# Routing raw rows in a mixture-of-experts block: where rows are normalised and weights split

**Profile.** How to read it: one execution, slowest core, us unless ns; L and a number is a source line. 1 busy time by engine, 2 the same in 40 slices (tenths; PEclk the granted TensorE clock), 3 DMA queues, 4 the chain that set the end, 5 groups by cost and what they waited for, 6 DMA issues and landing times. The chain is left out here.

```text
span 859.7 us, 21328 instructions
## 1 busy us (share of the span) xinstructions
PE 608.7 (71%) x6740; PEld 494.4 (58%) x6740; DVE 645.9 (75%) x2355; ACT 598.6 (70%) x1557; POOL 410.5 (48%) x559
## 2 busy tenths in 40 slices
PE   0065899999988899888888410059999999998000
PEld 0012778877767677667767200048888888887000
DVE  4697588899878788988897289038888888898143
ACT  0384899999988799889878450048888888887000
POOL 4001122212455324655655548718888888888300
PEclk9997799999999799989988555569999999999555
DMA  9982970000000000000001002122333333332599
GB/s 201 226 180 72 183 47 2 2 2 1 12 25 28 17 2 17 31 21 33 30 24 33 33 32 79 47 64 70 90 90 89 90 85 84 90 86 64 116 202 287
DMA packets 61778, 62.02 MB, mean 72 GB/s; under 512 B 20803, under 2 KB 51587, under 8 KB 60006
## 3 DMA queue, kind: packets, MB, share of 16 engines
q1 hardware_dynamic: 51478, 42.38, 23.4%
q0 software_dynamic: 8800, 17.98, 6.2%
q10 hardware_dynamic: 1392, 0.30, 0.3%
HBM read 36.18 MB, written 25.26 MB: 71 GB/s over the span
## 5 line engine op out<-in xcount | busy, mean ns | idle before, releaser
L783 ACT ACTIVATE L<-L,lmin 128x128 f32<-128x128 f32 x512 | 159.8, 401 | 0.2
L700 POOL DMA_INDIRECT expert_out<-yo,rows_all x142 | 139.2, 980 | 41.6 <-issue 21.4
L652 POOL DMA_INDIRECT routed<-pay,pos x128 | 135.8, 1061 | 42.3 <-issue 26.0
L631 POOL TENSOR_TENSOR og<-on,rden 128x256 f32<-128x256 f32 x64 | 39.4, 616 | 176.1 <-DVE on L1002 175.3
L875 ACT ACTIVATE hf<-S,b_sb,inv_hscale 128x256 f32<-128x256 f32 x214 | 105.2, 562 | 25.3 <-PE S L1440 25.2
L990 DVE CUSTOM_DVE_ANT_0 L<-S,biasN 128x128 f32<-128x128 f32 x512 | 115.0, 284 | 6.4 <-issue 5.8
L1237 DVE SCALAR_TENSOR_TENSOR hl<-hf,hscale,hh 128x512 f16<-128x512 f32 x142 | 106.7, 752 | 5.0
L975 DVE TENSOR_TENSOR pl<-PT,ph 128x512 f16<-128x512 f32 x128 | 84.9, 684 | 22.4 <-ACT ph L778 21.8
L620 POOL TENSOR_TENSOR xs<-x,xs 64x512 fp32r<-64x512 f32 x32 | 41.3, 1289 | 107.4 <-ACT xs L744 83.6
L1235 DVE TENSOR_SCALAR hh<-hf,hscale 128x512 f16<-128x512 f32 x142 | 73.8, 520 | 21.1 <-ACT hf L875 20.1
L1312 PEld LDWEIGHTS S<-k,q 32*128 32x128 f32 x1024 | 65.1, 194 | 34.0 <-ACT k L765 27.8
(11 more groups left out here) (232 smaller groups left out, 1721.6 us busy)
## 6 DMA issues: line engine op xcount, KB each, us to landing
rows_all<-routed SPq DMA_DIRECT2D x71, 132.0 KB
xt<-in_x SPq DMA_DIRECT2D x8, 512.0 KB, 12.5
shared<-in_L_conv_ln_w SPq DMA_DIRECT2D x8, 512.0 KB, 31.5
lnb_all<-in_L_conv_ln_b SPq DMA_DIRECT2D x8, 512.0 KB, 34.9
shared<-expert_out SPq DMA_DIRECT2D x16, 256.0 KB, 11.7
pay<-expert_out SPq DMA_DIRECT2D x16, 256.0 KB, 11.2
out<-xt SPq DMA_DIRECT2D x16, 256.0 KB, 9.3
expert_out<-yo,rows_all POOLq DMA_INDIRECT x142
```

Source lines behind the costliest of these rows:

```text
L652: pool.indirect_dma_start(routed, bass.IndirectOffsetOnAxis(ap=pos[:, slot, i:i + 1], axis=0), pay[:, i, :], None).then_inc(scattered[slot ...
L700: pool.indirect_dma_start(expert_out, bass.IndirectOffsetOnAxis(ap=row_place[t % IN_BUFS][:, k, W + 1:W + 2], axis=0), yo[t % YO_BUFS][:, ...
L783: last = nc.scalar.activation(L[p][:, h, i, :], L[p][:, h, i, :], ACT.Exp, scale=-1.0, bias=lmin[p][:, h * R + i:h * R + i + 1])
```

**Timings so far.**

| what | value |
|---|---|
| time, median of 3 runs | 862.02 us (861.38 to 864.7) |
| the profiled execution's own time | 861.51 us |
| its span in the profile | 859.7 us |
| mean granted clock of TensorE | 0.866 |
| busy: PE, DVE, ACT, POOL | 608.7, 645.9, 598.6, 410.5 us |
| GpSimd's last work for attention ends | 479.6 us |
| GpSimd's scatters after that | 48, the last issued at 561.41 us |
| first rows of the experts reach TensorE | 568.02 us |
| stretch 570 to 800 us (experts) | TensorE busy in nearly all of it |
| stretch 800 to 860 us (read back, add, store) | DMA share 0.97 |

**Computes.**

```python
x = x + attention(layernorm(x))            # 4 heads of 32, along each of the 128 rows of the image
t = x as 8192 tokens of 128 floats
n = layernorm(t)                           # over the 128 floats of a token
logits = n @ Wg + bg                       # 8 experts
w, e = top 2 of logits, softmax over the two
for each expert: h = gelu(n @ W1[e] + b1[e])      # 128 -> 512
                 out += w * (h @ W2[e] + b2[e])   # 512 -> 128
x = t + out
```

**Modification.** Rows are scattered raw, with their reciprocal deviation and shift in two of the four spare words, so `xt` becomes a view of `pay`, whose rows are 132 words long. The normalisation is done on the tiles that the experts load: one half (128 columns) by VectorE, the other by GpSimd, where it takes the place of the two memsets. The squares of the weights go to VectorE in eight pieces, in steps 3 to 6; the split goes to GpSimd (high part) and VectorE (low part) in sixteen pieces, three a step, from steps 9 and 10. Batches are of 5, 5, 3 and 3 groups, GpSimd sends up to six rows a step, the last batch takes its statistics in one step, and two waits of GpSimd's scatters are gone. The second result is read back into a buffer of its own with rows of 128 words.

```diff
-    PHASES = ((0, 3), (3, 7), (7, 10), (10, 13), (13, 16))
+    PHASES = ((0, 5), (5, 10), (10, 13), (13, 16))
+    AHEAD = 5
+    WP = E * HID // NQ
+    SQUARES, WSCALES, WPIECES = 3, 8, 3
-        xt = sb("xt", [P, HALF, W])
+        pay = sb("pay", [P, HALF, ROW])
+        xt, rstd_row, shift_row = pay[:, :, 0:W], pay[:, :, W + 2], pay[:, :, W + 3]
-        PER_STEP = 5
+        PER_STEP = 6
...
             known = sum(2 * R * (stop - first) for k, (first, stop) in enumerate(PHASES)
-                            if step_no > PHASE_READY[k] + 5)
-                done = min(known, done + PER_STEP) if step_no <= LAST + 1 else known
+                            if step_no >= PHASE_READY[k] + 5)
+                done = min(known, done + PER_STEP) if step_no <= LAST else known
...
+        def weight_pieces(s, first):
+            done = WPIECES * (s - first)
+            return range(max(0, min(done, 2 * WP)), max(0, min(done + WPIECES, 2 * WP)))
...
-                    for back, out_v in ((shared, outputs_v[0]), (pay, outputs_v[1])):
-                        sp.dma_start(back[f * C:(f + 1) * C, k, 0:W], out_v[f, :, k, :]).then_inc(y_in[c], 16)
+                    for back, out_v in ((shared, outputs_v[0]), (other_half, outputs_v[1])):
+                        sp.dma_start(back[f * C:(f + 1) * C, k, :], out_v[f, :, k, :]).then_inc(y_in[c], 16)
...
 GpSimd:
-                if slot == 0 and i % R == 0:
-                    pool.wait_ge(xn_ready, i // R + 1)
-                        if s == LAST + 2 and n == first:
-                            pool.wait_ge(totals_summed, len(PHASES))
+            def high_weight(j):
+                pool.wait_ge(hscale_ready, 1)
+                n = j // WP
+                nc.gpsimd.tensor_scalar(weight_piece(w_h, j), raw_piece(j), hscale[:, n:n + 1], None, ALU.mult).then_inc(w_high, 1)
...
+                for j in weight_pieces(s, WSCALES + 1):
+                    high_weight(j)
+                    pool.wait_ge(w_high, j + 1)
+            def normalise_second(t):
+                pool.wait_ge(rows_loaded[t % IN_BUFS], 16 * (t // IN_BUFS + 1))
+                half = rows_in[t % IN_BUFS][:, 1]
+                nc.gpsimd.tensor_scalar(half[:, 0:W], half[:, 0:W], half[:, W + 2:W + 3], half[:, W + 3:W + 4],
+                                        ALU.mult, ALU.add).then_inc(rows_second, 1)
             def pause(t):
-                nc.gpsimd.memset(placed[:], 0.0)
-                nc.gpsimd.memset(ranked[:], 0.0).then_inc(paused, 1)
-                pool.wait_ge(paused, t + 1)
+                if t + AHEAD < TILES:
+                    normalise_second(t + AHEAD)
+                    pool.wait_ge(rows_second, t + AHEAD + 1)
+                else:
+                    nc.gpsimd.memset(placed[:], 0.0).then_inc(paused, 1)
+                    pool.wait_ge(paused, t + AHEAD - TILES + 1)
+            for t in range(AHEAD):
+                normalise_second(t)
 ScalarE:
-                    last = nc.scalar.activation(pay[:, i, 0:W], xt[:, i, :], ACT.Identity, scale=rstd[:, i:i + 1],
-                                                bias=shift[:, i:i + 1])
...
-                if s == LAST - 1:
-                    square_weights()
-                if s == STEPS - 1:
-                    high_weights()
+                if k == len(PHASES) - 1:
+                    nc.scalar.activation(gelu_start[:], identity[:, 0:1], ACT.Gelu)
 VectorE:
+            def square_weight(j):
+                dve.wait_ge(ffn_in, 32)
+                chain.link(nc.vector.tensor_tensor_reduce(
+                    w_junk, raw_piece(j, 2 * NQ), raw_piece(j, 2 * NQ), scale=1.0, scalar=0.0, op0=ALU.mult, op1=ALU.add,
+                    accum_out=wsq_part[:, j // (WP // 2), j % (WP // 2):j % (WP // 2) + 1]))
+            def low_weight(j):
+                dve.wait_ge(w_high, j + 1)
+                n = j // WP
+                nc.vector.scalar_tensor_tensor(weight_piece(w_l, j), raw_piece(j), hscale[:, n:n + 1], weight_piece(w_h, j),
+                                               ALU.mult, ALU.subtract).then_inc(w_split, 1)
+            def weight_work(s, spot):
+                if SQUARES <= s < SQUARES + WP // 2 and spot < 2:
+                    square_weight(2 * (s - SQUARES) + spot)
+                if s == WSCALES - 1 and spot == 2:
+                    sum_weights()
+                for j in weight_pieces(s, WSCALES + 2)[spot:spot + 1]:
+                    low_weight(j)
...
+                closing = s == LAST - 1
+                if closing:
+                    group_statistics(fresh, 0, R)
+                    phase_variances(whole)
+                    phase_scales(whole, range(3))
...
+                if s == WSCALES:
+                    weight_scales()
+                weight_work(s, 1)
...
-            for n in range(2):
-                dve.wait_ge(w_high, n + 1)
-                nc.vector.scalar_tensor_tensor(w_l[n][:].rearrange("p e b d -> p (e b d)"),
-                                               w_raw[n][:].rearrange("p a r w -> p (a r w)"), hscale[:, n:n + 1],
-                                               w_h[n][:].rearrange("p e b d -> p (e b d)"), ALU.mult, ALU.subtract).then_inc(w_split, 1)
+            def normalise_first(t):
+                dve.wait_ge(rows_loaded[t % IN_BUFS], 16 * (t // IN_BUFS + 1))
+                half = rows_in[t % IN_BUFS][:, 0]
+                nc.vector.tensor_scalar(half[:, 0:W], half[:, 0:W], half[:, W + 2:W + 3], half[:, W + 3:W + 4],
+                                        ALU.mult, ALU.add).then_inc(rows_first, 1)
...
+                if s >= 0 and s + 3 < TILES:
+                    normalise_first(s + 3)
+            for t in range(3):
+                normalise_first(t)
 TensorE:
+                if s == WSCALES + 1:
+                    sum_squares(s - 3)
...
-                    pe.wait_ge(rows_loaded[b], 16 * (t // IN_BUFS + 1))
+                    pe.wait_ge(rows_first, t + 1)
+                    pe.wait_ge(rows_second, t + 1)
-            pe.wait_ge(w_split, 2)
+            pe.wait_ge(w_split, 2 * WP)
```

More of the change, by code:

```diff
@@ L103, in build @@
     B2_ROWS = 65
-    WPIECE = E * HID // UNITS
+    WP = E * HID // NQ
+    SQUARES, WSCALES, WPIECES = 3, 8, 3
     assert W == P and H == P and 2 * C == P and HC == P and UNITS % 2 == 0
@@ L115, in sem @@
             return ctx.enter_context(nc.semaphore(name))
-        xt = sb("xt", [P, HALF, W])
+        pay = sb("pay", [P, HALF, ROW])
+        pay_i = pay[:].bitcast(I32)
+        xt, rstd_row, shift_row = pay[:, :, 0:W], pay[:, :, W + 2], pay[:, :, W + 3]
         shared = sb("shared", [P, HALF, W])
@@ L144, in build @@
         wg_sb = sb("wg_sb", [P, E])
-        wsq = sb("wsq", [P, 2])
+        wsq_part = sb("wsq_part", [P, 2, WP // 2])
+        wsq = sb("wsq", [P, 4])
         hscale = sb("hscale", [P, 4])
@@ L166, in build @@
         gate_e = sb("gate_e", [P, MOST])
+        gelu_start = sb("gelu_start", [P, 1])
         posf = sb("posf", [P, 2, MOST])
@@ L183, in build @@
         b1_sq = sb("b1_sq", [P, E * HB])
-        b1_sum = sb("b1_sum", [P, 1])
         bgate_all = sb("bgate_all", [P, E])
@@ L194, in build @@
         preamble_memory.close()
-        pay = sb("pay", [P, HALF, ROW])
-        pay_i = pay[:].bitcast(I32)
+        w_all = sb("w_all", [P, 4, E, HB, P], F16)
+        w_h, w_l = ([w_all[:, k + n] for n in range(2)] for k in (0, 2))
+        w_junk = w_all[:, 2].rearrange("p e b d -> p (e b d)").bitcast(F32)[:, 0:2 * NQ]
         attention_memory = ExitStack()
@@ L237, in sbm @@
             return ctx.enter_context(nc.sbuf_tensor(name, shape, dt))
-        w_h = [sbm(f"w{n}_h", [P, E, HB, P], F16) for n in (1, 2)]
-        w_l = [sbm(f"w{n}_l", [P, E, HB, P], F16) for n in (1, 2)]
+        other_half = sbm("other_half", [P, HALF, W])
         b2_row = sbm("b2_row", [B2_ROWS, E * P])
@@ L289, in build @@
         bias_in = sem("bias_in")
-        bias_ready = sem("bias_ready")
         wrep_transposed = sem("wrep_transposed")
@@ L321, in build @@
         wsq_ready = sem("wsq_ready")
-        b1_summing = sem("b1_summing")
-        b1_summed = sem("b1_summed")
+        wsq_taken = sem("wsq_taken")
         dve_step2 = sem("dve_step2")
@@ L332, in build @@
         scales_ready = sem("scales_ready")
-        xn_ready = sem("xn_ready")
+        rows_first = sem("rows_first")
+        rows_second = sem("rows_second")
         xn_turned = sem("xn_turned")
@@ L390, in group_after @@
             return u // 2 if u % 2 == 1 and 0 < u < UNITS else None
[L392 to L397, removed]
         def phase_rows(k):
@@ L423, in scatter_at, with weight_piece, raw_piece @@
                 n -= 2 * rows_in_phase
+        def weight_pieces(s, first):
+            done = WPIECES * (s - first)
+            return range(max(0, min(done, 2 * WP)), max(0, min(done + WPIECES, 2 * WP)))
+        def weight_piece(w, j):
+            n, k = divmod(j, WP)
```

(90 more changed lines are left out.)

**Outcome.** Run time went up by 5.9%.

The changed kernel takes 913.6 us (median of 10 runs, 910.17 to 916.61), the kernel before 863.31 us: a ratio of 1.0586 (95% interval 1.0556 to 1.0615). The span grows from 859.7 to 911.3 us. The table cuts both spans at the same events: the start of VectorE's residual instruction for a given unit, TensorE's first transpose of an expert tile, and its last expert product. Unit 0 is the first; the residual of a unit comes three steps after the step in which the unit begins.

A forecast was written before the change was run, and what follows sets the result against it. The prediction took ScalarE and VectorE to bound attention, GpSimd's scatters the tail, and TensorE, busy 50.00 of 50 us, the experts. It summed 862 - 18 - 2 + 3 = 845 us and predicted 846 us, 834 to 859.

The forecast's parts named there:

- The shorter tail behind attention, 18 us: Between attention and experts: GpSimd's scatter tail loses 21 us, less 3 us for VectorE's remaining work, 18 us net.
- Attention, net zero: In attention, VectorE's added work costs about 12 us; one routing batch less and the freer ScalarE return as much.
- Six rows a step as a pure gain: GpSimd scatters six rows a step during attention, leaving 46 rows of 48 for the tail: 2.5 us gained.
- VectorE's load in the units, about 12 us: In attention's dozen units before routing, VectorE gains 25 us against some 1.4 us slack a unit: about 12 us longer.
- ScalarE's relief: In attention ScalarE loses its normalisation, 22.8 us; with one routing batch less this should return VectorE's about 12 us.
- The experts, 2 us gained: In the expert tiles, VectorE's extra 0.2 us per 3.1 us tile just fits, GpSimd's pause shortens: about 2 us gained.
- Reading in 512-byte pieces, 3 us: Input and output move between HBM and rows of 132 floats in pieces of 512 bytes: 3 us lost.
- The way to the other side: VectorE becomes the limit, attention 15 us longer, each of 71 tiles 0.1 us longer: about 867 us; chance of slower 0.10.

**Why the prediction was wrong.**

The forecast was 846 us (834 to 859); the kernel takes 913.6 us, 50 us more than before. The main cause is the order of work in GpSimd's queue. GpSimd computes the low part of each unit's input, `xs`, and TensorE cannot begin the unit without it. In each step GpSimd also multiplies two attention results by their gate values; each of these two gates waits for VectorE, and `xs` of the next unit follows the second. The change put more work between the second gate and `xs`: three pieces of the weight split (4.88 us) in the units where the weights are split, and two scattered rows in place of one in the routed units. Ahead of that gate GpSimd had idled, up to 6.6 us at a time in the kernel before. With the same instructions merely moved ahead of the gate, into the idle time, the kernel took 865.22 us, 0.5% above the kernel before (ratio 1.0051, interval 1.003 to 1.0072). That move gives back 48.4 us of the 50: 17.2 us by the pieces alone and 30.7 us by the rows alone (by the ratios to the kernel before on the same chip 46, 15 and 28 us).

Not all of this undoes a loss. With both moves the routed units took 8.2 us less than in the kernel before, which itself sent one row behind the gate, while attention as a whole still took 15.9 us longer than before (386.1 against 370.2 us). So the forecast of 846 us would have failed in the better order too, by 19 us.

Point by point:

- **The shorter tail behind attention, 18 us: right.** It shrank from 83.6 to 67.2 us. The rows stretched to 5 us while VectorE ran its large split instructions, and the wait on the totals, went, as read from the trace. One small term did not come: six rows a step were to leave 46 rows for the tail, worth 2.5 us, and 48 are left behind the last gate, as before.
- **Attention, net zero: wrong; this step failed.** The forecast set 12 us of added work on VectorE against one routing batch less and a freer ScalarE. Measured between VectorE's residual instructions of the first and the last unit, attention grew by 55.1 us. The step priced the split by VectorE's sixteen pieces alone and put GpSimd's sixteen at nothing, without a reason. They took 1.57 us each, 25.1 us in all, twice VectorE's 0.73 us for the same 512 columns. GpSimd was busy only half of the span, but what counted was what follows in its queue. With VectorE's pieces taken out of attention instead, the units with the split fell only from 126.6 to 120.5 us, with GpSimd's moved from 126.6 to 105.8.
- **Six rows a step as a pure gain: wrong.** They were counted as two rows fewer in the tail, 1.27 us each. The sixth row was sent behind the second gate, and GpSimd must also wait until the rows of the step have landed before it may go on to `xs`. TensorE's wait for `xs` in the routed units rose from 12.9 to 28.4 us, and the stretch by 14.1 us. With no row behind the gate the wait fell to 5.0 us, and the stretch became 10.3 us shorter than before the change.
- **VectorE's load in the units, about 12 us: the mechanism was right, and it is the smaller part.** The squares of the weights cost some 7.5 us (60.5 against 53.0 us when they are cut to 8 columns). In the units with the split VectorE is busy 99.36 of 106 us once GpSimd's pieces are out of the way, TensorE waits 11.8 us for it in place of 1.2, and the stretch is still 11 us longer than before. Together that is some 18 us. That VectorE holds the 11 us was read from these numbers and not tried further; with both moves the same stretch was 14.8 us longer, at a lower clock. ScalarE's relief, which was to pay for it, falls mostly in later units: of the 22.8 us, 5.3 lie in the units with the split.
- **The experts, 2 us gained: wrong sign, small size.** They took 7.9 us longer in the profile of the change, and 2.9 to 6.4 us longer in the five other runs that leave them as the change has them. VectorE's normalisation of 128 columns took 0.33 us and not 0.2, GpSimd's 0.5 us. After the change VectorE was busy 48.89 of 50 us, at 3.24 us a tile against 3.10 before. Leaving VectorE's part out returned 4.4 us, within what this stretch varied between runs; which engine sets the pace was not settled.
- **Reading in 512-byte pieces, 3 us: partly.** The eight input loads kept their queue for 17.86 us in place of 5.17, and the first residual came 5.3 us later, in the other runs with the same loads 1.7 to 5.3 us later. That the loads delay it was not tried. The last stretch, which was to lose too, did not change (64.8 and 64.5 us).
- **The way to the other side** was named as VectorE becoming the limit, with 867 us. The direction was there; the engine and the size were not.

How the rows could have told it: in the units before routing, GpSimd's row in the kernel before showed 4 to 7 us of idle time ahead of the second gate and `xs` right behind it, as here:

```profile
193.82 0.61 POOL L631 TENSOR_TENSOR og<-on,rden 128x256 f32<-128x256 f32 x1 [6.62 <-DVE on L1002]
194.58 1.27 POOL L620 TENSOR_TENSOR xs<-x,xs 64x512 fp32r<-64x512 f32 x1
```

Idle time in an engine that works in order is free only ahead of the instruction that waits. Work put behind it is on the path if what follows is awaited, and TensorE's waits on `xs` in the routed units of the kernel before (12.9 us) already said that it was.

The price of GpSimd's pieces had to be measured. The Trainium skill, "GPSIMD Engine Reference", section "Engine selection", calls GpSimd roughly line-rate with one input and about twice as slow as VectorE with two. This trace does not agree for this instruction, which has one tensor input: 1567 ns for 512 columns, against 734 ns for VectorE's instruction with two.

TensorE's clock fell beside these waits. In the units with the split the mean granted clock was 0.82, against 0.95 before, and TensorE was busy 99.20 us in place of 87.05 with nearly the same products, 12 of the 31 us. After one wait of 3.37 us for `xs` its first projection of 512 columns took 0.47 us at a granted clock of 1.0, the next 0.78 us at 0.5; these are its two levels, 2.4 and 1.2 GHz. What made the clock fall was not separated. With GpSimd's pieces moved the wait for `xs` was gone from these units in both runs; the clock was 0.89 in the one and 0.83 in the other, where the rows were moved as well.

**What to carry to other kernels.**

Before work is given to an engine that is half idle, look in its timeline at what it does next and who waits for that: idle time is free only if the work stands ahead of the wait that makes it. Price every instruction that a change adds on every engine, the small ones too, and take the price from that engine. When a changed kernel is slower with no engine full, sum the waits in the worst stretch and follow those that grew back to an operand that is late because of its engine's own queue; then move what stands ahead of it and measure, since the waits of several engines grow together.

**What was not expected of the hardware.**

- GpSimd's multiplication of 128x512 floats by a scale into fp16 took 1567 ns (1560 to 1582 over sixteen), more than twice VectorE's 734 ns for the other half of the split.
- GpSimd's `xs` took 1.76 us in place of 1.26 where VectorE's piece of the split had begun 0.09 us ahead of it, at 250.67 us. Why was not tried.
- With the second result read back into rows without a gap, SyncE issued its 32 loads at 0.60 us each. Before, every second one (the first result's) took 1.48 to 2.02 us from the thirteenth on. The last load landed 20.86 us after its issue, against 11.22 before, and the stretch did not become shorter.
